# Cross-attention with a mixture of experts: the products of the maxima, one by one among those of the scores

### What is the reference?

```python
def _L0_xattn_ref(x, y, Wq, bq, Wk, bk, Wv, bv, Wo, bo):
    ...
    q = _split_heads(x @ Wq + bq)
    k = _split_heads(y @ Wk + bk)
    v = _split_heads(y @ Wv + bv)
    scores = jnp.einsum('bhqd,bhkd->bhqk', q, k) * scale
    weights = jax.nn.softmax(scores, axis=-1)
    out = jnp.einsum('bhqk,bhkd->bhqd', weights, v)
    ...
    return out @ Wo + bo

def _L0_ffn_ref(x, router_w, router_b, expert_w, expert_b):
    ...
    logits = xt @ router_w + router_b
    probs = jax.nn.softmax(logits, axis=-1)
    gate = jnp.max(probs, axis=-1)
    idx = jnp.argmax(probs, axis=-1)
    out_all = jnp.einsum('th,ehd->ted', xt, expert_w) + expert_b[None, :, :]
    e_out = jnp.take_along_axis(out_all, idx[:, None, None], axis=1)[:, 0, :]
    y = gate[:, None] * e_out
    return y.reshape(b, s, h)

...
    x = x + _L0_xattn_ref(_layernorm(x, axis=-1), ctx_768, ...)
    x = x + _L0_ffn_ref(_layernorm(x, axis=-1), ...)
```

### What does the change do?

A job `SM` replaces two jobs of scores and the job of maxima between them. Before, TensorE got four scores, four subtractions, eight maxima, four scores, four subtractions. Now it gets four scores; then subtraction and maxima product of each row group in turn; then score and maxima product of each row group in turn; then four subtractions. The products, the banks, the semaphores and the number of instructions are the same. Where there is no next batch, the order stays.

```diff
--- before.py
+++ after.py
@@ -180,13 +180,13 @@
                 plan = [("xT", 1, 0), ("v", 0, 0), ("mx", 0, 1), ("keys", 1, 0), ("q", 1, 0), ("xT", 2, 0),
                         ("nm", 0, 0), ("v", 1, 0), ("bvo", 0, 0)]
             elif step == SORT:
-                plan = [("pv", k, 1), ("S", step, 0), ("S", step, 1), ("oT", k, 0), ("oT", k, 1), ("x2T", k - 1, 0),
-                        ("pv", step, 0), ("lg", k - 1, 0), ("aT", k, 0), ("S", step, 2), ("S", step, 3),
+                plan = [("pv", k, 1), ("SM", step, 0), ("oT", k, 0), ("oT", k, 1), ("x2T", k - 1, 0),
+                        ("pv", step, 0), ("lg", k - 1, 0), ("aT", k, 0), ("SM", step, 1),
                         ("rank", 0, 0), ("wo", k, 0)]
             else:
-                plan = [("pv", k, 1), ("S", step, 0), ("mx", m, 0), ("S", step, 1), ("oT", k, 0), ("oT", k, 1),
+                plan = [("pv", k, 1), ("SM", step, 0), ("oT", k, 0), ("oT", k, 1),
                         ("x2T", k - 1, 0), ("q", f, 0),
-                        ("pv", step, 0), ("aT", k, 0), ("S", step, 2), ("mx", m, 1), ("S", step, 3), ("wo", k, 0),
+                        ("pv", step, 0), ("aT", k, 0), ("SM", step, 1), ("wo", k, 0),
                         ("v", f, 0), ("lg", k - 1, 0), ("nm", m, 0), ("xT", f + 1, 0)]
             return [j for j in plan if valid(j[1])]
 
@@ -218,8 +218,10 @@
         def banks_of(j):
 
             kind, b, k = j
-            if kind in ("S", "tile", "ctx", "keys"):
+            if kind in ("tile", "ctx", "keys"):
                 return []
+            if kind == "SM":
+                return [("mx", b + MAXI, RG * k + r) for r in range(RG) if valid(b + MAXI)]
             if kind == "mx":
                 return [("mx", b, RG * k + r) for r in range(RG)]
             return [j]
@@ -497,8 +499,8 @@
                     "ctx": take_ctxT, "keys": take_keys}
             for step in STEPS:
                 for kind, b, c in jobs_at(step):
-                    if kind == "S" and c % PAR == PAR - 1:
-                        take_scores(b, c // PAR)
+                    if kind == "SM":
+                        take_scores(b, c)
                     elif kind == "pv":
                         take_pv(b, c)
                     elif kind in take:
@@ -833,44 +835,65 @@
                     pe.wait_ge(*freed_by(before[j]))
                 return bank_of[j]
 
-            def maxima(b, i):
-
-                if i == 0:
+            def maxima_of(b, i, c, r):
+
+                if i == 0 and c == 0 and r == 0:
                     pe.wait_ge(S["q_sb"], C * (b + 1))
                     if b % HB == 0:
                         pe.wait_ge(S["kz_act"], PAR * (b // HB + 1))
                         pe.wait_ge(S["kz_dve"], PAR * (b // HB + 1))
+                rows = group_rows(r)
+                dst = freed(("mx", b, RG * i + r)) if c == 0 else bank_of["mx", b, RG * i + r]
+                last = m_(dst[:, c * PAR * SK:(c + 1) * PAR * SK].rearrange("p (r k) -> p r k", r=PAR),
+                          qT[rows, b % QRING, c, i * P:(i + 1) * P], kz[rows, c, :, b * SK:(b + 1) * SK],
+                          start=True, stop=True)
+                if c == C - 1:
+                    last.then_inc(S["mx"], 1)
+
+            def maxima(b, i):
+
                 for c in range(C):
                     for r in range(RG):
-                        rows = group_rows(r)
-                        dst = freed(("mx", b, RG * i + r)) if c == 0 else bank_of["mx", b, RG * i + r]
-                        last = m_(dst[:, c * PAR * SK:(c + 1) * PAR * SK].rearrange("p (r k) -> p r k", r=PAR),
-                                  qT[rows, b % QRING, c, i * P:(i + 1) * P], kz[rows, c, :, b * SK:(b + 1) * SK],
-                                  start=True, stop=True)
-                        if c == C - 1:
-                            last.then_inc(S["mx"], 1)
-
-            def scores(b, c, par):
+                        maxima_of(b, i, c, r)
+
+            def scores_of(b, c, par, r):
 
                 n = U * b + RG * c
-                if n == 0 and par == 0:
+                rows = group_rows(r)
+                if par == 0 and n >= RG:
+                    pe.wait_ge(S["exp"], n - RG + r + 1)
+                m_(s_ps[r][0:SK, par * SQ:(par + 1) * SQ], kz[rows, c, par, b * SK:(b + 1) * SK],
+                   qT[rows, b % QRING, c, :], start=True, stop=False)
+
+            def subtract_of(b, c, par, r):
+
+                rows = group_rows(r)
+                last = m_(s_ps[r][0:SK, par * SQ:(par + 1) * SQ], pick[rows, 4 * r + 2 * c + par, :],
+                          nmaxT[rows, :], start=False, stop=True)
+                if par == PAR - 1:
+                    last.then_inc(S["scores"], 1)
+
+
+            def scores(b, c):
+
+                if b == 0 and c == 0:
                     pe.wait_ge(S["pick"], 2)
                     pe.wait_ge(S["kz_act"], 2 * PAR)
                     pe.wait_ge(S["kz_dve"], 2 * PAR)
-                if c == 0 and par == 0:
+                if c == 0:
                     pe.wait_ge(S["nm_sb"], b + 1)
                 for r in range(RG):
-                    rows = group_rows(r)
-                    if par == 0 and n >= RG:
-                        pe.wait_ge(S["exp"], n - RG + r + 1)
-                    m_(s_ps[r][0:SK, par * SQ:(par + 1) * SQ], kz[rows, c, par, b * SK:(b + 1) * SK],
-                       qT[rows, b % QRING, c, :], start=True, stop=False)
+                    scores_of(b, c, 0, r)
                 for r in range(RG):
-                    rows = group_rows(r)
-                    last = m_(s_ps[r][0:SK, par * SQ:(par + 1) * SQ], pick[rows, 4 * r + 2 * c + par, :],
-                              nmaxT[rows, :], start=False, stop=True)
-                    if par == PAR - 1:
-                        last.then_inc(S["scores"], 1)
+                    subtract_of(b, c, 0, r)
+                    if valid(b + MAXI):
+                        maxima_of(b + MAXI, c, 0, r)
+                for r in range(RG):
+                    scores_of(b, c, 1, r)
+                    if valid(b + MAXI):
+                        maxima_of(b + MAXI, c, 1, r)
+                for r in range(RG):
+                    subtract_of(b, c, 1, r)
 
             def weighted(b, c):
 
@@ -889,8 +912,8 @@
 
             def job(j):
                 kind, b, k = j
-                if kind == "S":
-                    return scores(b, k // PAR, k % PAR)
+                if kind == "SM":
+                    return scores(b, k)
                 if kind == "ctx":
                     return context(b)
                 if kind == "keys":
```

### Where does the old version spend its time?

One profiled execution on the slowest core, in us unless ns is written; L12 is line 12 of the kernel. 1 busy time (PEld: TensorE's weight loads), 2 busy tenths in 40 slices (PEclk: granted clock), 3 DMA queues, 4 the chain that ended last, 5 costly groups with the idle time before them and its releaser, 6 DMA issues.

```text
span 202.3 us, 4378 instructions
## 1 busy us (share of the span) xinstructions
PE 177.6 (88%) x1523; PEld 122.0 (60%) x1523; DVE 117.9 (58%) x384; ACT 79.9 (39%) x169; POOL 67.6 (33%) x104
## 2 busy tenths in 40 slices
PE   0596999999999999999999998429999999999960
PEld 0464875676877777777676866215646867754420
DVE  0338755357744765285265736803798377778963
ACT  2225257656574755756556575110102332200000
POOL 3408551401804407205023050687430000017760
PEclk9999999999999999999999999955999999999998
DMA  5999990000000000000000000122250646624574
GB/s 148 233 364 374 383 336 0 3 2 3 2 3 0 3 0 3 2 3 0 5 0 3 0 3 0 52 78 105 81 156 26 205 138 190 198 79 142 181 248 158
DMA packets 18099, 19.78 MB, mean 98 GB/s; under 512 B 2998, under 2 KB 15518, under 8 KB 18078
## 3 DMA queue, kind: packets, MB, share of 16 engines
q1 hardware_dynamic: 16080, 15.68, 23.9%
q0 software_dynamic: 1152, 3.15, 5.0%
q10 hardware_dynamic: 846, 0.67, 1.4%
HBM read 10.84 MB, written 8.65 MB: 96 GB/s over the span
## 4 chain that ended last, share of the span: by engine, by line
PE 62%; POOL 11%; DVE 9%; issue 9%; DMA 5%; DVEq 3%; POOLq 1%; ACT 1%; ACTq 0%
PE bank L886 8%; PE s_ps L866 8%; PE bank L956 7%; PE bank L916 6%; PE bank L971 6%; PE bank L847 5%; POOL xn L400 5%; PE bank L943 4%; PE bank L989 3%; PE s_ps L1009 3%; PE bank L925 3%; DVE ys L687 2%; PE bank L949 2%; DMA x_sb<-in_x_dram 2%; PE bank L963 2%
## 5 line engine op out<-in xcount | busy, mean ns | idle before, releaser
L562 DVE TENSOR_REDUCE smax<-bank 128x4 f32<-128x308 f32 x64 | 26.1, 470 | 36.2 <-PE bank L847 36.1
L479 ACT ACTIVATE probs<-s_ps 77x512 f32<-77x512 f32 x64 | 32.7, 590 | 20.6 <-PE s_ps L870 20.6
L971 PE MATMUL bank<-we_sb,xn2T 128*128 128x512 f32 x64 | 30.1, 625 | 0.0
L338 POOL TENSOR_TENSOR rstd<-mv,minus_half 128x2 f32<-128x2 f32 x8 | 5.7, 706 | 60.6 <-DVE mv L542 60.5
L866 PE MATMUL s_ps<-qT,kz 32*77 32x256 f32 x256 | 23.4, 389 | 0.0
L400 POOL DMA_INDIRECT xn<-sorted_y,row x12 | 11.7, 976 | 34.5 <-DMA sorted_y<-ys 31.1
L1009 PE MATMUL s_ps<-we_sb,xsT 128*128 x76 | 20.6, 394 | 0.8 <-ACT xsT L487 0.5
L971 PEld LDWEIGHTS bank<-we_sb,xn2T 128*128 128x128 f32 x64 | 12.7, 202 | 14.1 <-issue 13.9
L765 DVE SCALAR_TENSOR_TENSOR x_sb<-bank,ohg,x_sb 128x256 f32<-128x256 f32 x32 | 15.4, 480 | 4.2 <-PE bank L971 3.8
L886 PE MATMUL bank<-probs,vaug 77*32 77x256 f32 x256 | 17.5, 386 | 0.0
L751 DVE SCALAR_TENSOR_TENSOR x_sb<-be_sb,ohg,x_sb 128x256 f32<-128x256 f32 x32 | 15.5, 484 | 3.1 <-issue 3.1
(11 more groups left out here) (110 smaller groups left out, 272.4 us busy)
## 6 DMA issues: line engine op xcount, KB each, us to landing
xs<-sorted_x SPq DMA_DIRECT2D x19, 128.0 KB, 2.2
sorted_y<-ys SPq DMA_DIRECT2D x19, 128.0 KB, 1.8
x_sb<-in_x_dram SPq DMA_DIRECT2D x8, 256.0 KB, 7.2
we_sb<-in_L_ffn_expert_w_dram SPq DMA_DIRECT2D x8, 256.0 KB, 6.3
out_dram<-x_sb SPq DMA_DIRECT2D x6, 256.0 KB, 2.6
sorted_x<-zeros SPq DMA_DIRECT2D x5, 256.0 KB, 6.1
sorted_x<-zeros SPq DMA_DIRECT2D x3, 384.0 KB, 6.2
be_sb<-in_L_ffn_expert_b_dram SPq DMA_DIRECT2D x8, 128.0 KB, 5.9
```

The source lines that it names most:

```text
L479: a.activation(probs[:, n % U].rearrange("p r s -> p (r s)"), s_ps[r][0:SK, :], ACT.Exp).then_inc(S["exp"], 1)
L562: v.tensor_reduce(smax[:, i, 4 * r:4 * r + 4], bank_of["mx", b, k][:, 0:4 * SK].rearrange("p (h k) -> p h k", k=SK), AX_X, ALU.max).then_i ...
L971: last = m_(dst[:], xn2T[:, c, t // T % 2, t % T * P:(t % T + 1) * P], we_sb[:, c, 2 * e2:2 * e2 + 2, :].rearrange("p e n -> p (e n)"), st ...
```

### How long did it take before?

| | |
|---|---|
| time, median of 3 runs | 204.56 us (204.39 to 204.62) |
| profiled execution, its own time | 204.02 us |
| its span | 202.3 us |
| PE (TensorE matmul) busy | 177.6 us, 88% |
| PEld (TensorE weight load) busy | 122.0 us, 60% |
| DVE (VectorE) busy | 117.9 us, 58% |
| ACT (ScalarE) busy | 79.9 us, 39% |
| POOL (GpSimd) busy | 67.6 us, 33% |

### What happened to the run time?

Run time went up by 1.8%.

The changed kernel takes 208.56 us (median of 4 runs, 207.39 to 208.74) against 204.59 us (204.39 to 204.70) of the kernel before on the same chip: ratio 1.0183, with a 95% interval of 1.0144 to 1.0222. The profiled execution took 208.73 us with a span of 207.0 us.

What follows compares the result with a forecast made beforehand. The prediction took TensorE to bound the kernel where the change acts. It idles 0.3 us in each of 14 stretches, 14 x 0.3 = 4.2 us, giving 208.8 us, with a range of 204.8 to 213.5 us.

Steps and rivals of the forecast that it cites:

- TensorE bounds the stage: Between 36 and 116 us TensorE is busy without a gap, so whatever delays it there is added to the end.
- The reduction starts later by the length of the second scores: First reduction of each stretch: 0.43 us later, less a few hundredths to a tenth for hidden weight loads; estimated 0.3 us.
- There is no slack between the reduction and TensorE: Behind each stretch, the reduction is level with TensorE; weight loads already have it as releaser of 0.3 us idle each.
- The subtractions behind the maxima are shorter than a reduction: At each stretch's end, the subtractions left cannot cover the reduction, so TensorE idles: 14 x 0.3 = 4.2 us.
- The worse case: In 14 stretches, three to four products in a row on one row group hold the others back: 9 us.
- The way to the other side: Better load mix shortens each stretch, the reduction starts no later, TensorE gains 0.06 us a stretch: 203.7 us; faster 0.12.

### Why was the prediction right, and where two of its steps were off?

**The main cause.** In the changed order the second maxima product of each row group stands behind the second score product of that group. So VectorE can start to reduce the first maxima bank only 0.40 us later in the first stretch of a step (1.75 us after the first scores instead of 1.35 us) and 0.44 us later in the second (1.76 us instead of 1.32 us). TensorE's next job writes into this bank and may start only when VectorE has reduced it. In the old order it had some 0.15 us to spare, so it starts 0.25 us later in the first stretch and 0.29 us later in the second. Fourteen such stretches take 93.38 us instead of 89.49 us, which is nearly all of the measured difference: 208.56 us against 204.59 us. Runs show it from three sides. With the maxima product ahead of the score in each pair, still one by one, the time was that of the kernel before (ratio 1.0001, 0.9965 to 1.0036; 14 stretches in 89.58 us). With whole blocks of four and nothing one by one, but the second maxima behind the second scores, the loss was there in full (14 stretches in 93.61 us). And with reductions so short that the bank is free in time (0.18 us instead of 0.47 us), the changed order took 89.11 us for the 14 stretches, the old order 88.90 us.

**TensorE bounds the stage, so a delay in it counts in full.** Right: 3.89 us more in the 14 stretches, 3.97 us more in the medians.

**The reduction starts later by the length of the second scores, 0.43 us, less some hidden weight loading.** Right in its cause, with too much taken off. The reduction started 0.40 us later in the first stretch of a step and 0.44 us later in the second, so next to nothing was given back. The prediction put a few hundredths to a tenth on the hidden loads, which leaves 0.33 to 0.41 us, and still wrote 0.3 us: its own terms would have given 4.6 to 5.7 us in 14 stretches, against 3.89 us measured.

**There is no slack between the reduction and TensorE.** Wrong. The prediction read the idle time of weight loads that is put down to the reduction (0.3 us each) as proof that the reduction already gated TensorE. It did not. In the kernel before, the first reduction of the stretch that starts at 78.07 was over at 79.90:

```profile
79.42 0.48 DVE L562 TENSOR_REDUCE smax<-bank 128x4 f32<-128x308 f32 x1 [2.43 <-PE bank L847]
```

In the changed kernel, where the load does wait for it, it starts 0.53 us after the start of a reduction of the same length (67.59 to 68.12). By that measure the load could have started at 79.95 before; it started at 80.10. Some 0.15 us was free, and as much in the second stretch of a step (86.20 + 0.53 = 86.73, against 86.88). With the reduction cut to 0.31 us and to 0.18 us in the kernel before, the load started at the same distance from the first scores (2.04 and 2.03 us against 2.03 us) and a step stayed at 13.96 us. So the sums are 0.40 - 0.15 = 0.25 us and 0.44 - 0.15 = 0.29 us, which is what was measured in the two stretches. That the predicted 0.3 us for each of the 14 stretches came close was in part luck: a delay that was put too small met a slack that was left out.

**The subtractions behind the maxima are shorter than a reduction, so TensorE idles.** Right: the trace after has idle matmul time released by the reduction in every stretch, about 0.2 us each in the steady ones, where there was none.

**The worse case: three or four products in a row on one row group hold the others back.** This would have cost 9 us. It did not happen. The stretch ends as before: the last subtraction starts 1.83 us after the first scores, against 1.84 us before. The run that kept this pairing but with the maxima product first lost nothing.

**The way to the other side: a better mix of weight loads shortens the stretch and gains 0.06 us in each.** It did not come about either, by the same two numbers. The next array-wide job is bound to the last subtraction in one case and to the bank's release in the other, and neither got earlier.

**What sets the start when the reduction does not.** The weight load of the full array starts 0.19 to 0.20 us after the last row-group product has started, in every run in which the bank was free by then, whether the reduction ended 0.1 or 0.5 us before. The Trainium skill's page "TensorEngine Tiling (Array Packing)", Key Properties, has it that "changing tiling mode (not just tile) drains the TensorE"; the traces agree, as such a load never starts early here, while loads of one row group start among the products of others.

**What stays open.** The times of the last pairs are less sharp than their traces: with reductions over 38 keys the changed order stood 2.6 us above the old order by the medians and 1.87 us by the 14 stretches, with those over 8 keys 0.68 us against 0.2 us. The kernel before with reductions over 38 keys gained more than its stretches show (ratio 0.9883, 0.9838 to 0.9927, from four runs; 0.6 us in the stretches). The stage behind the attention, which no edit touches, took 85.4 to 87.6 us in the profiles, and single runs of the kernel before spread over 3 us on one of the two chips. I put the rest down to that, but no run isolates it.

### What carries over to other kernels?

When products for a waiting engine are interleaved with others, look at the last product of the first buffer that the other engine hands back, not at the length of the mixed stretch: moving it 0.40 us later cost 0.25 to 0.29 us a stretch, while the stretch kept its length. The finer order costs nothing that these runs can show if that product stays early, as the variant with the maxima product ahead of the score shows. And to find the slack of a release, subtract the releaser's end from the waiter's start, or shorten the releaser; the name in an idle bracket does not prove that it came last.

### What was not expected of the hardware?

- Products of different row groups overtake each other. In the kernel before, all sixteen maxima instructions stand ahead of the second scores in the program, yet three of the latter start first. Rows of its timeline behind the ones shown at the start:

```profile
79.22 0.39 PE L866 MATMUL s_ps<-qT,kz 32*77 32x256 f32 x3
79.34 0.29 PE L847 MATMUL bank<-kz,qT 32*128 32x154 f32 x1
```

  With it goes that the order across groups hardly mattered: 89.49 and 89.58 us for the same sequence within each group, 93.38 and 93.61 us for the other. The Trainium skill's page "TensorE: Matmul & The Clock Gate", Part 3, The mechanism, calls matmuls strictly first in, first out in start and end, with only weight loads pulled ahead. The measured starts differ from that for matmuls on different row groups, and the measurement decides.
- The reduction on VectorE took 0.47, 0.31 and 0.18 us for 308, 152 and 32 columns: halving what it reads saved 0.16 us, a third.
